# Where VectorE makes the one-hot keys two chunks ahead, in the first and third edge stage of a four-layer graph network

## The chip, the cores and the metric

The kernel runs on one core of a Trainium2 chip. Its time is the device time of one execution in microseconds (us). Before the change the median of three runs was 8964.09 us (8960.57 to 8965.57).

## The reference

Four graph layers follow each other over 12,500 nodes of 32 features and 212,500 edges that are sorted by destination. Each layer is followed by a residual sum and a layer norm. The change touches the gathers of layers 0 and 2, which are the same sum over edges with another weight around it:

```python
def _L0_gnn_ref(X, W, src_idx, dst_idx):
    agg = jax.ops.segment_sum(X[src_idx], dst_idx, num_segments=N_NODES)
    return agg @ W

def _L2_gnn_ref(x, W, b, src, dst):
    out_norm = jax.lax.rsqrt(jnp.maximum(out_deg, 1.0))    # degrees by src
    in_norm = jax.lax.rsqrt(jnp.maximum(in_deg, 1.0))      # degrees by dst
    h = x * out_norm[:, None]
    msgs = h[src]
    agg = jax.ops.segment_sum(msgs, dst, num_segments=N_NODES)
    return agg * in_norm[:, None] @ W + b

x = _layernorm(x + _L0_gnn_ref(x, L0_gnn_W, src, dst), axis=-1)
x = _layernorm(x + _L1_gnn_ref(x, ...attention and GRU..., src, dst), axis=-1)
x = _layernorm(x + _L2_gnn_ref(x, L2_gnn_W, L2_gnn_b, src, dst), axis=-1)
x = _layernorm(x + _L3_gnn_ref(x, edge_index, edge_attr_4, edge_attr_8, ...), axis=-1)
```

Layer 3 puts the eight radial numbers of each edge through two small dense layers with silu. That part does not depend on x.

## The kernel before

The program is a row of stages with a barrier between them: for each layer an edge stage (gather the source row of each edge and form running sums), a short border stage, and a node stage. `edge_stage_plain` is the edge stage of layer 0 (the first) and of layer 2 (the third). The attention layer's edge stage, which lies between them, and the tensor product's at the end are other functions.

An edge stage holds 128 x 1664 edges, 1664 to a partition. They are taken in 52 chunks of J = 32 columns, in a loop of PAIRS = 26 passes with two turns each, so that b = 0 and b = 1 name the two buffers; the text calls turn s the one in which chunk s is scanned. A chunk's rows come in two ways. The first J - k columns are gathered by GpSimd, one indirect DMA to a column (L315 to L326). The last k columns (k = 5 in the first stage, 6 in the third) are looked up by TensorE: VectorE makes a one-hot matrix from the keys of the chunk (`make_picks`, L272, ten comparisons at L276 into `picks`), TensorE multiplies it with a table that is split into three bf16 parts, 30 matmuls to a column (`product`, L284, L294), and VectorE masks and sums each result (`take` L308, `put` L312). The column products use 5 PSUM banks in the first stage and 4 in the third. TensorE waits for a bank's last `take` (`used`) before it writes it again.

VectorE's turn s is, in order: wait until the store of chunk s - 1 has landed (`buf_free`, L600), make the mask for chunk s + 1 (L282), take and put the columns of chunk s + 1, make the keys of chunk s + 2 (L626), wait for the gathered rows of chunk s (L627), scan them in 32 instructions (L347), carry the last column over (L349), and raise `scanned`. In the first stage the taking is interleaved with four groups of one-hot matrices (L619, L621) from which TensorE counts the nodes' degrees (L671). These use two buffers, so group q waits until TensorE has counted group q - 2 (`oh_used`, L616).

TensorE's order in turn s of the first stage is the k products of chunk s + 1, then the four counts of chunk s. In the third stage it computes layer 3's radial layers (L377, L367) in four steps per turn, with the six products of chunk s + 1 spread among them as 1, 2, 1, 2. ScalarE applies the silu (L409, L395) and issues the stores and loads of that part.

SyncE's queue in turn s is: wait for the keys made of chunk s (`picks_made`, L513), load the key values of chunk s + 2 (L515, issued at L241), wait for the rows of chunk s, load the indices of chunk s + 2 (L517), wait for `scanned` of chunk s and store it (L520). Because it works in this order, the key values of chunk s + 2 are asked for right behind the store of chunk s - 1. GpSimd begins the gathers of chunk s + 2 when the store of chunk s has landed.

Of the kernel before, what the change touches and what calls it, by code (L numbers as in the profile page):

```python
# [105 lines left out]
def bcast(ap, axis, count):  # L106

    ap = ap.unsqueeze(axis)
    return ap.broadcast_to([count if k == axis else n for k, n in enumerate(ap.shape)])
# [233 lines left out]
def scan_rows(nc, g, dve, i, b, buf, carry, width):  # L343

    cont = g.cont[:, chunk_cols(i, b)]
    for f in range(width):
        nc.vector.tensor_tensor_scan(buf[:, b, :, f], cont, buf[:, b, :, f], carry[:, f:f + 1], ALU.mult, ALU.add)  # L347
    dve.drain()
    nc.vector.tensor_copy(carry[:, 0:width], buf[:, b, J - 1, :])  # L349
# [77 lines left out]
def edge_stage_plain(nc, g, name, table, rows, k, banks, weights=None):  # L427
# [6 lines left out]
    with ExitStack() as ph:  # L434
# [4 lines left out]
        col = Columns(nc, g, sb, name, table, k, D, banks)  # L439
# [28 lines left out]
        with nc.Block() as block:  # L468
# [61 lines left out]
            def _(dve):  # L530
# [66 lines left out]
                    col.put(buf[:, 0, J - k + c, :], c)  # L597
                with dve.Fori(0, PAIRS) as i:
                    for b in range(2):
                        dve.wait_ge(s.buf_free[1 - b], 16 * i + (16 + 16 * b))  # L600
                        col.make_mask(dve, i + b, 1 - b)
                        dve.drain()
                        if not first:
                            for c in range(k):
                                col.take(dve, i + b, 1 - b, c)
                                if c:
                                    col.put(buf[:, 1 - b, J - k + c - 1, :], c - 1)
                                dve.drain()
                            col.put(buf[:, 1 - b, J - 1, :], k - 1)
                        if first:  # L610
                            for q in range(J // OH):
                                h = q % 2
                                mine = range(q * k // (J // OH), (q + 1) * k // (J // OH))
                                for c in mine:
                                    col.take(dve, i + b, 1 - b, c)
                                dve.wait_ge(oh_used[h], i * (J // OH) + (b * (J // OH) + q) // 2 + 1)  # L616
                                cols = bass.ds(i * (2 * J) + (b * J + q * OH), OH)
                                for e in range(2):
                                    nc.vector.tensor_tensor(onehot_hi[:, h, e], bcast(iota_ps[:, 0:NP_], 1, OH),  # L619
                                                            bcast(hi[:, e, cols], 2, NP_), ALU.is_equal)  # L620
                                    nc.vector.tensor_tensor(onehot_lo[:, h, e], bcast(iota_ps[:, 0:NC_], 1, OH),  # L621
                                                            bcast(lo[:, e, cols], 2, NC_), ALU.is_equal)
                                dve.drain().then_inc(oh_made[h], 1)  # L623
                                for c in mine:
                                    col.put(buf[:, 1 - b, J - k + c, :], c)
                        col.make_picks(dve, i + 1, b)  # L626
                        dve.wait_ge(s.rows_in[b], (16 * (J - k)) * i + 16 * (J - k))  # L627
                        scan_rows(nc, g, dve, i, b, buf, g.carry, D)
                        dve.drain().then_inc(s.scanned[b], 1)
# [1288 lines left out]
```

## Time and profile before

| | us |
|---|---|
| median of three runs | 8964.09 |
| lowest, highest | 8960.57, 8965.57 |
| the profiled execution's own time | 8966.39 |
| its span | 8964.6 |

| engine | busy us (share of the span) |
|---|---|
| TensorE, matmul (PE) | 6515.4 (73%) |
| TensorE, weight load (PEld) | 4397.4 (49%) |
| VectorE (DVE) | 5939.1 (66%) |
| ScalarE (ACT) | 2083.3 (23%) |
| GpSimd (POOL) | 6171.5 (69%) |

A table like this averages over stages with different limits. The first edge stage runs to about 2070 us, the attention layer's from about 2410 to 4080 us, the third from about 4400 to 6400 us, the tensor product's from about 6600 to 8760 us. The page's chain of waits covers only the last 2% of the span, so the limits of the first and third stage have to be read from the waits and the order of time within one turn. In the rows, "idle before" is what an engine waited just ahead of the instruction, and the arrow names what released it. "issue" means that the profile shows no releaser. SPq and ACTq are DMA issues by SyncE and ScalarE.

### The profile page before, as it was taken

Reading aid. Unit: us, or ns where it says so; the run is one execution under the profiler, and the core shown is the slowest. Engines: PE = TensorE matmul, PEld = TensorE weight load, DVE = VectorE, ACT = ScalarE, POOL = GpSimd, SP = SyncE. Lnnn points to the kernel's source line nnn. Section 1 sums busy time; section 2 is a strip of 40 time slices with the busy share of each in tenths; the row PEclk is TensorE's granted clock in tenths of the full one; section 3 lists DMA queues with packets and bytes.
Section 4 is the critical chain, followed back from the end, with each engine's and each line's share of the span. In section 5 each row is a group of like instructions: output and inputs, shape, how many; then the busy total and the mean of one; then the engine's idle time right before and its main releaser. Section 6 shows DMA issues by size and latency. Waiting matters only on the chain. (4 is left out here: it accounts for less than half of the span.)

```text
span 8964.6 us, 107266 instructions
## 1 busy us (share of the span) xinstructions
PE 6515.4 (73%) x35352; PEld 4397.4 (49%) x35352; DVE 5939.1 (66%) x11177; ACT 2083.3 (23%) x4742; POOL 6171.5 (69%) x6293
## 2 busy tenths in 40 slices
PE   4777777773298888895699999999546666666663
PEld 3555555552165555554455555555334554455442
DVE  6888888884198888886433344433357887788774
ACT  0000000000144444443211111111124333433341
POOL 5666666665677777775466666666577777777775
PEclk9888888885699999997799999999755555555555
DMA  1111111111033332332222222222222222222221
GB/s 53 31 31 31 31 31 31 31 31 37 20 95 94 94 94 88 91 93 86 54 60 58 62 62 62 62 58 59 53 46 49 52 54 49 49 52 54 49 49 31
DMA packets 330305, 496.62 MB, mean 55 GB/s; under 512 B 144989, under 2 KB 289887, under 8 KB 312383
## 3 DMA queue, kind: packets, MB, share of 16 engines
q0 software_dynamic: 200992, 112.85, 7.8%
q10 hardware_dynamic: 32760, 214.49, 7.2%
q1 hardware_dynamic: 96510, 168.78, 6.5%
q8 instruction: 18, 0.29, 0.0%
q14 instruction: 25, 0.20, 0.0%
HBM read 229.67 MB, written 266.00 MB: 55 GB/s over the span
## 5 line engine op out<-in xcount | busy, mean ns | idle before, releaser
L294 PE MATMUL ps<-e_col_parts,e_col_picks 125*128 125x320 bf16 (+1 forms) x27030 | 4153.0, 318 | 747.5 <-ACT e_col_parts L264 298.1
L294 PEld LDWEIGHTS ps<-e_col_parts,e_col_picks 125*128 125x128 bf16 x27030 | 2736.5, 102 | 2232.0 <-issue 921.6
L1657 POOL DMA_INDIRECT e_gat<-x,idx x1664 | 1712.8, 1029 | 522.5 <-issue 506.8
L1694 PE MATMUL ps<-w3p,e_h 65*128 65x256 f32 x3328 | 1457.9, 639 | 795.7 <-DVEq L1769 754.0
L325 POOL DMA_INDIRECT e_rows<-table,idx x1352 | 1303.1, 964 | 774.7 <-issue 728.0
L325 POOL DMA_INDIRECT e_rows<-in_x,idx x1404 | 1357.7, 967 | 668.9 <-issue 668.9
L1694 PEld LDWEIGHTS ps<-w3p,e_h 65*128 65x128 f32 x3328 | 1094.3, 334 | 1158.7 <-DVEq L1769 833.6
L1100 POOL DMA_INDIRECT e_gat<-table,idx x1352 | 1303.6, 964 | 443.2 <-issue 410.8
L308 DVE TENSOR_TENSOR e_col_masked<-ps,e_col_mask 128x320 f32<-128x320 f32 (+1 forms) x901 | 445.5, 499 | 1102.1 <-PE ps L294 1085.4
L1770 DVE TENSOR_REDUCE e_red<-e_prod 128x384 f32<-128x3072 f32 x208 | 697.4, 3353 | 24.7
L347 DVE TENSOR_TENSOR_SCAN e_rows<-cont,carry,e_rows 128x32 f32<-128x32 f32 x3328 | 620.3, 267 | 31.5 <-issue 31.5
L619 DVE TENSOR_TENSOR e_onehot_hi<-ps,e_hi 128x1000 bf16<-128x1000 f32 x416 | 495.3, 1191 | 168.7 <-PE ps L671 168.7
L671 PE MATMUL ps<-e_onehot_lo,e_onehot_hi 128*125 128x100 bf16 x3328 | 294.8, 260 | 371.9 <-DVEq L623 371.9
L276 DVE TENSOR_SCALAR e_col_picks<-e_col_keys,key_of 125x768 bf16<-125x768 f16 (+1 forms) x1620 | 548.8, 410 | 8.8 <-issue 5.2
L1714 ACT ACTIVATE e_cv<-e_gat,e_sh 128x24 f32<-128x24 f32 x1664 | 517.8, 311 | 0.0
L1256 DVE TENSOR_TENSOR_SCAN e_msg<-ps,e_msg 128x1024 f32<-128x1024 f32 x208 | 474.7, 2282 | 8.9 <-issue 6.9
L875 POOL DMA_INDIRECT n_agg<-rows,n_nidx x400 | 387.1, 968 | 133.9 <-issue 119.5
L1713 ACT ACTIVATE e_fac<-e_gat,e_sh 128x8 f32<-128x8 f32 x1664 | 475.3, 286 | 0.0
L671 PEld LDWEIGHTS ps<-e_onehot_lo,e_onehot_hi 128*125 128x125 bf16 x3328 | 281.3, 178 | 385.9 <-issue 383.9
L1765 DVE TENSOR_TENSOR e_prod<-ps,e_fac 128x1536 f32<-128x1536 f32 x208 | 364.0, 1750 | 157.0 <-ACT e_cv L1714 157.0
L774 ACT ACT_TABLE_LOAD x1 | 1.3, 1283 | 1983.6 <-PEq L468 1983.6
L409 ACT ACTIVATE e_h<-ps,b 128x512 f32<-128x512 f32 x208 | 142.9, 687 | 1281.4 <-PE ps L377 1281.1
(289 smaller groups left out, 4905.1 us busy)
## 6 DMA issues: line engine op xcount, KB each, us to landing
rows<-e_acc ACTq DMA_DIRECT2D x52, 2176.0 KB
rows<-e_rows SPq DMA_DIRECT2D x104, 512.0 KB, 2.8
hidden<-e_h ACTq DMA_DIRECT2D x104, 512.0 KB, 5.2
e_h<-hidden SPq DMA_DIRECT2D x52, 1024.0 KB, 7.7
e_gat<-x,idx POOLq DMA_INDIRECT x1664
rows<-e_out ACTq DMA_DIRECT2D x52, 512.0 KB
e_rows<-in_x,idx POOLq DMA_INDIRECT x1404, 2.3
e_gat<-table,idx POOLq DMA_INDIRECT x1352
```

The source lines that it names most:

```text
L276: self.nc.vector.tensor_scalar(self.picks[:, b, t, :], self.keys[:, b, :], self.g.key_of[0:NP_, t:t + 1], None, ALU.is_equal)
L294: last = self.nc.tensor.matmul(out, self.picks[:, b, t, c * P:(c + 1) * P], self.parts[:, t, n].rearrange("p f j -> p (f j)"), start=(t == ...
L325: pool.indirect_dma_start(buf[:, b, j, :], None, table, bass.IndirectOffsetOnAxis(g.idx[:, b, j:j + 1], 0)).then_inc(s.rows_in[b], 16)
L347: nc.vector.tensor_tensor_scan(buf[:, b, :, f], cont, buf[:, b, :, f], carry[:, f:f + 1], ALU.mult, ALU.add)
L619: nc.vector.tensor_tensor(onehot_hi[:, h, e], bcast(iota_ps[:, 0:NP_], 1, OH), bcast(hi[:, e, cols], 2, NP_), ALU.is_equal)
L671: last = nc.tensor.matmul(g.ps[0:NP_, e, 0:NC_], onehot_hi[:, h, e, c, :], onehot_lo[:, h, e, c, :], start=False, stop=False)
L1100: pool.indirect_dma_start(gat[:, b, j, :], None, g.table1[:, :], bass.IndirectOffsetOnAxis(g.idx[:, b, j:j + 1], 0)).then_inc(s.rows_in[b] ...
L1657: pool.indirect_dma_start(gat[:, b, j, :], None, g.x3[:, :], bass.IndirectOffsetOnAxis(g.idx[:, b, j:j + 1], 0)).then_inc(s.rows_in[b], 16)
L1694: last = nc.tensor.matmul(g.ps[:, 4 * k + c // 2, (c % 2) * NTP:(c % 2 + 1) * NTP], h2[:, b, at:at + P], g.w3p[:, :], start=True, stop=True)
L1713: nc.scalar.mul(fac[:, b, j, 0, :], gat[:, b, j, 0:MUL], sh[:, b, j, 0:1])
L1714: last = nc.scalar.mul(cv[:, b, j], gat[:, b, j, MUL:D].rearrange("p (u i) -> p i u", i=3), sh[:, b, j, 0:1])
L1770: v.tensor_reduce(red[:, c0:c1].rearrange("p c f w -> p (c f w)"), prod[:, k].rearrange("p c f w u -> p (c f w) u"), AX.X, ALU.add)
```

## The change

In `edge_stage_plain`, the call that makes the keys of chunk s + 2 moves from behind the taking of columns to the very front of VectorE's turn, ahead of the wait for the store. Where it stood, a drain stands now. Both stages that use the function are changed.

```diff
                 with dve.Fori(0, PAIRS) as i:
                     for b in range(2):
+                        col.make_picks(dve, i + 1, b)
                         dve.wait_ge(s.buf_free[1 - b], 16 * i + (16 + 16 * b))
                         col.make_mask(dve, i + b, 1 - b)
                         dve.drain()
@@ -623,7 +624,7 @@
                                 dve.drain().then_inc(oh_made[h], 1)
                                 for c in mine:
                                     col.put(buf[:, 1 - b, J - k + c, :], c)
-                        col.make_picks(dve, i + 1, b)
+                        dve.drain()
                         dve.wait_ge(s.rows_in[b], (16 * (J - k)) * i + 16 * (J - k))
                         scan_rows(nc, g, dve, i, b, buf, g.carry, D)
                         dve.drain().then_inc(s.scanned[b], 1)
```

VectorE in the first edge stage, from the last puts of a turn to the mask of the next turn, in the kernel before. `e_col_picks` is the one-hot matrix made from the key values `e_col_keys`, `e0_col_key_in` the key values' arrival, `gathered` that of the gathered rows, `e0_buf_free` the store's landing:

```order
L312 TENSOR_REDUCE e_rows<-e_col_masked 128x32 x2
L274 ISA
L276 TENSOR_SCALAR e_col_picks<-e_col_keys,key_of 125x640 [waits e0_col_key_in0]
L276 TENSOR_SCALAR e_col_picks<-e_col_keys,key_of 125x640 x9
L627 ISA
L347 ISA [waits gathered0_0]
L347 SCALAR_TENSOR_TENSOR e_rows<-cont,carry,e_rows 128x32 x32
L349 COPY carry<-e_rows 128x32
L600 REGISTER_ALU
L282 ISA [waits e0_buf_free0]
L282 TENSOR_TENSOR e_col_mask<-low,low_of 128x50
```

The same place in the changed kernel, whose lines behind the insertion are one higher:

```order
L312 TENSOR_REDUCE e_rows<-e_col_masked 128x32 x2
L628 ISA
L347 ISA [waits gathered0_0]
L347 SCALAR_TENSOR_TENSOR e_rows<-cont,carry,e_rows 128x32 x32
L349 COPY carry<-e_rows 128x32
L276 TENSOR_SCALAR e_col_picks<-e_col_keys,key_of 125x640 [waits e0_col_key_in1]
L276 TENSOR_SCALAR e_col_picks<-e_col_keys,key_of 125x640 x9
L601 REGISTER_ALU
L282 ISA [waits e0_buf_free0]
L282 TENSOR_TENSOR e_col_mask<-low,low_of 128x50
```

The ten comparisons, with their wait for the key values, moved from ahead of the scan to behind it. They are now those of the chunk after, and the wait for the store stands behind them.

VectorE in the third edge stage, from the last column's take to the next turn's mask, in the kernel before:

```order
L308 TENSOR_TENSOR e_col_masked<-ps,e_col_mask 128x320
L312 TENSOR_REDUCE e_rows<-e_col_masked 128x32 x2
L274 ISA
L276 TENSOR_SCALAR e_col_picks<-e_col_keys,key_of 125x768 x10
L627 ISA
L347 ISA
L347 SCALAR_TENSOR_TENSOR e_rows<-cont,carry,e_rows 128x32 x32
L349 COPY carry<-e_rows 128x32
L600 REGISTER_ALU
L282 ISA
L282 TENSOR_TENSOR e_col_mask<-low,low_of 128x60
```

In the changed kernel:

```order
L308 TENSOR_TENSOR e_col_masked<-ps,e_col_mask 128x320
L312 TENSOR_REDUCE e_rows<-e_col_masked 128x32 x2
L628 ISA
L347 ISA
L347 SCALAR_TENSOR_TENSOR e_rows<-cont,carry,e_rows 128x32 x32
L349 COPY carry<-e_rows 128x32
L276 TENSOR_SCALAR e_col_picks<-e_col_keys,key_of 125x768 x10
L601 REGISTER_ALU
L282 ISA
L282 TENSOR_TENSOR e_col_mask<-low,low_of 128x60
```

Here too the scan comes up to the last puts, and the keys follow it. Nothing moved on TensorE, GpSimd, ScalarE and SyncE.

## Rows read from the trace of the kernel before

**Rows 1.** The two stages whole: length, busy us and (count) by engine, clock, DMA, GB/s.
```profile
4442.36:6399.61 1957.25, 1770.80 (x9964) 1049.03 (x9962) 773.46 (x2856) 311.69 (x432) 1244.50 (x1300) 0.94 0.24 61
151.71:2066.74 1915.03, 1426.56 (x10885) 1057.42 (x10883) 1537.40 (x3570) 0.00 (x0) 1287.49 (x1350) 0.82 0.12 30
```

**Rows 2.** Waits, first edge stage, 151.7 to 2066.7 us: us in total, times, longest.
```profile
DVE e_col_mask L282 <- DMA rows<-e_rows: 162.3, 51, 3.3
DVE e_onehot_hi L619 <- PE ps L671: 161.9, 51, 3.6
...
PE ps L294 <- DVEq L277: 116.0, 50, 2.5
```

**Rows 3.** VectorE timeline, one turn of it: start, length, line, count, [idle before <-releaser].
```profile
1005.84 3.18 DVE L276 TENSOR_SCALAR e_col_picks<-e_col_keys,key_of 125x640 bf16<-125x640 f16 x10
1009.24 5.96 DVE L347 TENSOR_TENSOR_SCAN e_rows<-cont,carry,e_rows 128x32 f32<-128x32 f32 x32 [0.22 <-issue]
1015.28 0.43 DVE L349 COPY carry<-e_rows 128x32 f32<-128x32 f32 x1
1018.84 0.21 DVE L282 TENSOR_TENSOR e_col_mask<-low,low_of 128x50 f32<-128x50 f32 x1 [3.12 <-DMA rows<-e_rows]
...
1032.91 1.20 DVE L619 TENSOR_TENSOR e_onehot_hi<-ps,e_hi 128x1000 bf16<-128x1000 f32 x1 [3.18 <-PE ps L671]
...
1046.88 6.05 DVE L347 TENSOR_TENSOR_SCAN e_rows<-cont,carry,e_rows 128x32 f32<-128x32 f32 x32 [0.44 <-issue]
```

**Rows 4.** TensorE timeline, the same turn.
```profile
1005.10 1.92 PE L671 MATMUL ps<-e_onehot_lo,e_onehot_hi 128*125 128x100 bf16 x16 [3.58 <-DVEq L623]
1009.29 22.56 PE L294 MATMUL ps<-e_col_parts,e_col_picks 125*128 125x320 bf16 x150 [2.27 <-DVEq L277]
```

**Rows 5.** GpSimd timeline, third edge stage.
```profile
5444.97 0.94 POOL L325 DMA_INDIRECT e_rows<-table,idx  x1 [0.30 <-issue]
```

**Rows 6.** Waits, third edge stage, 4442.3 to 6399.6 us.
```profile
PE ps L294 <- DVEq L277: 157.8, 50, 3.4
```

**Rows 7.** TensorE timeline, third edge stage, one turn and the next's start.
```profile
5433.61 5.91 PE L294 MATMUL ps<-e_col_parts,e_col_picks 125*128 125x320 bf16 x30 [2.97 <-DVEq L277]
5439.45 1.12 PE L377 MATMUL ps<-e_rad,w 16*128 16x512 f32 x2
...
5451.73 4.24 PE L294 MATMUL ps<-e_col_parts,e_col_picks 125*128 125x320 bf16 x30
...
5467.41 1.12 PE L377 MATMUL ps<-e_rad,w 16*128 16x512 f32 x2
5471.79 5.64 PE L294 MATMUL ps<-e_col_parts,e_col_picks 125*128 125x320 bf16 x30 [3.25 <-DVEq L277]
```

**Rows 8.** One microsecond of the third edge stage, with the granted clock.
```profile
5435.00:5436.00 1.00, 1.00 (x6) 0.55 (x4) 1.00 (x7) 0.00 (x0) 0.69 (x2) 0.50 0.48 139
```

**Rows 9.** SyncE's DMA issues, first edge stage, the turn of rows 3.
```profile
1015.91 0.35 SPq L520 DMA_DIRECT2D rows<-e_rows  x1
1016.94 0.28 SPq L241 DMA_DIRECT2D e_col_keys<-keys  x1
1017.52 0.33 SPq L517 DMA_DIRECT2D idx<-in_src_cols  x1
```

**Rows 10.** DMA issues, 900 to 1200 us: count, KB each, median us to landing.
```profile
rows<-e_rows SPq DMA_DIRECT2D x8, 512.0 KB, 2.8
e_rows<-in_x,idx POOLq DMA_INDIRECT x217, 2.3
...
idx<-in_src_cols SPq DMA_DIRECT2D x8, 16.0 KB, 3.3
```

**Rows 11.** One-microsecond stretches behind the issues of rows 9.
```profile
1019.00:1020.00 1.00, 1.00 (x9) 0.70 (x8) 0.83 (x3) 0.00 (x0) 0.56 (x1) 1.00 0.32 89
1020.00:1021.00 1.00, 1.00 (x10) 0.72 (x8) 1.00 (x2) 0.00 (x0) 0.69 (x2) 1.00 0.01 3
```

**Rows 12.** ScalarE timeline, third edge stage.
```profile
5473.65 0.69 ACT L409 ACTIVATE e_h<-ps,b 128x512 f32<-128x512 f32 x1
```

## The prediction, made before the changed kernel ran

> **What bounds the kernel now.** I first read the whole-stage windows [rows 1]. Between its first and last store (51 turns) the first edge stage takes 1915.03 us, 37.55 us a turn, and the third 1957.25 us, 38.38 us a turn. No engine is full in the first. In the third TensorE is busy 1770.80 of 1957.25 us, at a mean granted clock of 0.94. So I went on to the waits and then to one turn of each stage.
>
> First stage [rows 2]: in each turn VectorE waits 3.2 us for the store of the last chunk, then 3.2 us for TensorE to free a one-hot buffer. TensorE waits 2.3 us for the keys. The timelines show the circle [rows 3, 4]. TensorE makes the last count of a turn, to 1007.02, waits until VectorE has made the keys, then runs the 150 matmuls of the next chunk (22.56 us) and counts. Only then may VectorE begin its third one-hot group (1032.91, after 3.18 us idle), and the turn's last count follows from that. This circle is closed through the keys, so they are on the path. GpSimd is not: a gather takes 1287.49 / 1350 = 0.954 us [rows 1] with a gap of 0.30 us ahead of it [rows 5], and the 27 of a turn 33.9 us. The rest is waiting for a free buffer.
>
> Third stage [rows 6, 7]: TensorE waits 157.8 us in 50 turns, 3.16 us each, for the keys. Behind that gap the first column's 30 matmuls take 5.91 and 5.64 us, against 4.24 us for the same 30 in the middle of the turn. The granted clock beneath the first column is 0.50, that is 1.2 GHz, for most of its length [rows 8]; 4.24 us is the length at 2.4 GHz. So the wait costs twice: itself, and about 1.5 us of slow matmuls.
>
> **What is removed.** Nothing is computed less. Ten comparisons a turn (3.18 us in the first stage) move from ahead of the scan to behind it, where the wait for the store (3.12 us) stood idle [rows 3]. The drain that takes their place waits for the puts, as the one at the end of the keys did: nothing. TensorE finds its keys made a turn early, so its wait for them goes in both stages.
>
> **What is added: a wait for the key values.** Before, these had been loaded long before VectorE read them. Now VectorE wants them at once, while SyncE asks for them only behind the store. The scan's carry copy ends at 1015.71, the store is issued at 1015.91, the key load at 1016.94, the indices at 1017.52 [rows 3, 9]. When the key load lands no row shows. The store lands in 2.8 us. The upper end is the landing of the index load behind it, 1017.52 + 3.3 = 1020.8, which is 3.9 us after the issue [rows 10]. DMA traffic falls from a share of 0.32 to 0.01 at about 1020 [rows 11], so the data is through by then. I take 3.1 us, near the store's row. The shortest landing in the rows, a gather's 2.3 us, is the lower end [rows 10]. From the end of the copy it is 1.23 us more, but in every other turn SyncE issues some 0.3 us sooner; so I take 4.2 us, bounds 3.4 to 5.1. Call it K. Behind this wait stand on VectorE the keys, the mask and all the taking, and TensorE's counts wait for those. The store wait (3.12 us) lies wholly beneath it.
>
> The Trainium skill bears on this ("DMA: Bandwidth & Descriptors", Rules for kernel authors): issue a DMA early, compute, and wait on its semaphore late. The change does the opposite, and the trace agrees that nothing cheap lies between: 1.23 us to the issue. The same page's fit for one transfer, 2.0 us plus bytes over 436 GB/s (Anatomy of one DMA, for GpSimd's path), would as an estimate put the landing of these 160,000 bytes at 2.4 us. VectorE's circle would then be shorter than TensorE's below, and the total about 18 us lower than mine.
>
> **First stage, new turn.** VectorE's own work, from scan to scan 1009.24 to 1046.88 = 37.64 us, less the buffer wait 3.18, the store wait 3.12 and the keys at their old place 3.35 (3.18 and what surrounds them), is 28.0 us; with the keys at the new place 3.5 and K that is 31.5 + K [rows 3]. The neighbouring turns are about 0.1 shorter, so 31.4 + 4.2 = 35.6 us, bounds 34.8 to 36.5. TensorE's circle is 37.55 - 2.3 = 35.25 us [rows 1, 2]; it starts its products straight behind the last count, so the clock may rise sooner, which I bound at 1 us less. The turn is the greater of the two: 35.6 us, bounds 34.8 to 36.5. Gain 1.95 x 51 = 99 us, bounds 54 to 140. GpSimd with 33.9 us is still not the bound. The wait that follows the removed ones is that for the key values.
>
> **Third stage, new turn.** TensorE without the gap: from 5439.45 to the end of the radial matmuls at 5468.53 is 29.1 us, plus the first column at full clock 4.24, is 33.3 us [rows 7]. Every second turn ScalarE is late with the first silu behind its DMA issues: that ends at 5474.34 [rows 12], where TensorE would now want it at 5468.53 + 4.24 + 1.06 = 5473.8, half a microsecond. With it I take 33.7 us, bounds 33.2 to 34.5. VectorE is busy only 773.46 / 51 = 15.2 us a turn [rows 1]. Between the last take and the next first take it now has puts 1.0, scan 6.5, K 4.2, keys 3.6 and mask 0.4, about 16 us. TensorE meanwhile can fill four banks (4 x 4.24 us) and two pairs of radial matmuls (4.2 us), 21 us; about 5 us are left before it stalls. GpSimd needs 26 x (0.957 + 0.30) = 32.7 us [rows 1, 5], close but under. Gain (38.38 - 33.7) x 51 = 239 us, bounds 198 to 264.
>
> **Sum.** At each stage's two ends the keys no longer lie between the last take and the last scan, and the first ones hide: 3 us a stage, 6 us. 99 + 239 + 6 = 344 us off the profiled execution's 8966.4 us gives 8622 us. The median is 2.3 us under that execution, so against it the same change would read 8620; I give 8622.
>
> **Rivals.**
> 1. The clock does not come back in the third stage: the first column stays near 5.8 us, and only the 3.16 us wait goes, 161 us. For it: columns after the ScalarE wait could still be slow. Against it: the gap is what precedes the slow matmuls. 8966 - 99 - 161 - 6 = 8700 us.
> 2. The first stage gains nothing, because K is 6.1 us and VectorE's circle is again 37.5. For it: store, keys and indices go out within 2 us. Against it: traffic is over at 1020. 8966 - 239 - 6 = 8721 us.
> 3. The landing is short (2.3 us) and the clock rises earlier in the products: 34.8 us a turn, 140 us in the first stage, and 33.3 in the third, 259 us. 8966 - 140 - 259 - 6 = 8561 us.
> 4. Slower: the key load lands so late that VectorE's circle outgrows both gains. Place: the wait in front of the keys in the first stage, where each us of K costs 51. It decides from K = 6.1 + 245 / 51 = 10.9 us, a landing of 9.7 us. At K = 12 the first stage's turn is 43.4, 298 us lost, 245 won elsewhere: 9019 us. Against it: the index load issued behind it lands in 3.3 us.
> 5. Nothing changes, because gathers pace both stages whatever VectorE does: 8966 us. For it: GpSimd is the engine with the least slack (33.9 of 37.55). Against it: the third stage's wait for a free buffer, 1957 - 1300 x 1.257 = 323 us.
>
> **Chances.** Forecast 0.60, its own range 8590 to 8660; rival 1 0.12; rival 2 0.09; rival 3 0.12; rival 4 0.03; rival 5 0.04. Faster by over 0.2% (18 us, about what a measurement of this kernel tells from none) 0.93, within 0.2% 0.04, slower 0.03. The range leaves out rivals 4 and 5 and little else: 8550 to 8735 us.
>
> **What would show it.** In the profile after: TensorE's wait for the keys is gone in both stages; VectorE waits about 4 us ahead of the keys (the DMA of the key values), and nothing ahead of the mask; the wait for the one-hot buffer shrinks from 3.2 us to under 1; turns of 35.6 and 33.7 us; the first column of the third stage takes 4.2 us and its mean clock is above 0.97. A wait over 6 us ahead of the keys, a slow first column, or turns of 33 to 34 us in the first stage would prove a step wrong.

## The result, and the profile after

The changed kernel takes 8768.33 us (median of four runs, 8763.31 to 8776.61), against 8964.83 us before on the same chip (four runs). The ratio is 0.9785, with a 95% interval of 0.9772 to 0.9797. The change makes the kernel 2.2% faster. The time is still 146 us above the 8622 us forecast, and outside the range of 8550 to 8735 us. The profiled execution has a span of 8774.9 us, 189.7 us under that of the kernel before.

The engines' busy times in its profile:

```profile
PE 6471.2 (74%) x35352; PEld 4386.6 (50%) x35352; DVE 5940.0 (68%) x11177; ACT 2078.0 (24%) x4742; POOL 6167.8 (70%) x6293
```

VectorE, ScalarE and GpSimd are as busy as before, to within 6 us. TensorE is 44 us less busy with the same number of matmuls, so some of them ran at the higher clock. The two stages between their first and last store (51 turns each), in the columns of [rows 1]:

```profile
146.85:2012.49 1865.64, 1406.69 (x10884) 1055.80 (x10882) 1534.77 (x3570) 0.00 (x0) 1284.94 (x1350) 0.83 0.14 31
4387.16:6212.00 1824.84, 1745.44 (x9961) 1040.81 (x9959) 777.51 (x2856) 307.22 (x432) 1246.04 (x1300) 0.95 0.28 65
```

The first stage's turn is 1865.64 / 51 = 36.58 us instead of 37.55, the third's 1824.84 / 51 = 35.78 us instead of 38.38. That is 49 and 132 us; 8 us more went outside of these two stretches. The forecast had 99, 239 and 6.

The waits of the first stage (total in us, times, longest):

```profile
PE ps L672 <- DVEq L624: 453.7, 153, 3.9
DVE e_col_picks L276 <- DMA e_col_keys<-keys: 266.1, 51, 6.4
DVE e_col_mask L282 <- issue: 16.8, 51, 0.3
```

The three waits of [rows 2] are gone: VectorE's for the store (what is left ahead of the mask is 0.3 us a turn), its wait for a one-hot buffer, and TensorE's for the keys. One wait stands in their place, 266.1 us for the key values, 5.2 us a turn. TensorE's wait for VectorE's one-hot groups (L672) grew from 364.2 us (102 waits) in the same stretch before to 453.7 us (153 waits): it now waits for three groups of a turn instead of two, as it is done with its products before VectorE has them ready.

Two turns, SyncE's issues first and then VectorE:

```profile
660.22 0.36 SPq L520 DMA_DIRECT2D rows<-e_rows  x1
660.95 0.29 SPq L241 DMA_DIRECT2D e_col_keys<-keys  x1
661.63 0.34 SPq L517 DMA_DIRECT2D idx<-in_src_cols  x1
695.98 0.35 SPq L520 DMA_DIRECT2D rows<-e_rows  x1
697.00 0.28 SPq L241 DMA_DIRECT2D e_col_keys<-keys  x1
701.15 0.33 SPq L517 DMA_DIRECT2D idx<-in_src_cols  x1
```

```profile
664.57 3.19 DVE L276 TENSOR_SCALAR e_col_picks<-e_col_keys,key_of 125x640 bf16<-125x640 f16 x10 [4.59 <-DMA e_col_keys<-keys]
668.08 0.21 DVE L282 TENSOR_TENSOR e_col_mask<-low,low_of 128x50 f32<-128x50 f32 x1 [0.32 <-issue]
...
701.92 3.19 DVE L276 TENSOR_SCALAR e_col_picks<-e_col_keys,key_of 125x640 bf16<-125x640 f16 x10 [6.14 <-DMA e_col_keys<-keys]
```

The key load goes out 0.73 or 1.02 us behind the store (1.03 us in [rows 9]). The keys start 3.6 us after its issue in the first turn (660.95 to 664.57) and 4.9 us after it in the second (697.00 to 701.92). Over the 51 turns it is 4.1 us in the mean, 3.4 at least and 5.2 at most. The load goes out 1.1 us after the end of the carry copy in the mean, and 1.1 + 4.1 is the 5.2 us of the wait.

The third stage's waits:

```profile
DVE e_col_picks L276 <- DMA e_col_keys<-keys: 303.5, 51, 6.8
...
PE ps L367 <- ACT e_h L409: 54.1, 25, 2.4
```

Here VectorE waits even longer for the key values, 6.0 us a turn, and it costs nothing. But TensorE has a wait that it did not have before, 25 times 2.2 us for ScalarE's silu of the first radial layer. It decides the stage: the distances between the stores alternate, 33.2 us and 38.5 us, through all 51 turns. Every second turn is as fast as the forecast has it without a wait for ScalarE (33.3 us), and the others are no faster than before (38.4 us). The place where a long turn loses its time, TensorE first:

```profile
5345.72 4.25 PE L294 MATMUL ps<-e_col_parts,e_col_picks 125*128 125x320 bf16 x30
5349.90 1.12 PE L377 MATMUL ps<-e_rad,w 16*128 16x512 f32 x2
5353.19 2.04 PE L367 MATMUL ps<-e_h,w 128*128 128x512 f32 x2 [2.17 <-ACT e_h L409]
5355.02 10.37 PE L294 MATMUL ps<-e_col_parts,e_col_picks 125*128 125x320 bf16 x60
```

ScalarE at that place, with its DMA issues (ACTq):

```profile
5345.69 1.14 ACTq L400 DMA_DIRECT2D hidden<-e_h  x2
5347.02 3.70 ACTq L355 DMA_DIRECT2D e_rad<-in_edge_rad  x2
5351.06 1.28 ACT L409 ACT_TABLE_LOAD   x1 [5.60 <-issue]
5352.35 1.27 ACT L409 ACTIVATE e_h<-ps,b 128x512 f32<-128x512 f32 x2
```

And single microseconds behind it; the granted clock is the third number from the right:

```profile
5352.00:5353.00 1.00, 0.00 (x0) 0.00 (x0) 0.00 (x0) 0.99 (x3) 0.70 (x2) 0.69 0.51 137
5357.00:5358.00 1.00, 1.00 (x6) 0.54 (x5) 1.00 (x4) 0.00 (x0) 0.69 (x2) 0.50 0.00 0
5360.00:5361.00 1.00, 1.00 (x9) 0.72 (x8) 0.50 (x3) 0.00 (x0) 0.69 (x2) 1.00 0.11 16
```

TensorE wants the silu's result at 5351.02 (the end of L377). ScalarE has issued two stores and two radial loads, the loads taking 3.70 us, and then reloads its function table; its silu ends only at 5353.0. TensorE waits 2.17 us. The clock has then fallen to 0.50, 1.2 GHz, and the next pair of radial matmuls takes 2.04 us instead of 1.12, the next two columns 10.37 us instead of 8.31. By 5360 the clock is back. The wait (2.17 us) and the slow matmuls (0.92 and 2.06 us) make 5.2 of the 5.3 us between the two kinds of turn.

### The profile page after: what moved, and what is told of

Same layout as the page of the kernel before. It is cut to its first block and busy times, and to the rows that moved or that the text cites. A ratio compares the mean times of both kernels' runs of the same rounds, so it can differ in the third digit from the quotient of the medians.

```text
span 8774.9 us, 107370 instructions
## 1 busy us (share of the span) xinstructions
PE 6471.2 (74%) x35352; PEld 4386.6 (50%) x35352; DVE 5940.0 (68%) x11177; ACT 2078.0 (24%) x4742; POOL 6167.8 (70%) x6293
## 5 line engine op out<-in xcount | busy, mean ns | idle before, releaser
L294 PE MATMUL ps<-e_col_parts,e_col_picks 125*128 125x320 bf16 (+1 forms) x27030 | 4090.7, 315 | 463.3 <-ACT e_col_parts L264 298.3
L672 PE MATMUL ps<-e_onehot_lo,e_onehot_hi 128*125 128x100 bf16 x3328 | 312.1, 264 | 460.7 <-DVEq L624 460.7
L672 PEld LDWEIGHTS ps<-e_onehot_lo,e_onehot_hi 128*125 128x125 bf16 x3328 | 293.6, 182 | 479.6 <-issue 477.7
L622 DVE TENSOR_TENSOR e_onehot_lo<-ps,e_lo 128x800 bf16<-128x800 f32 x416 | 408.4, 982 | 0.0
```

The source lines that it names most:

```text
L294: last = self.nc.tensor.matmul(out, self.picks[:, b, t, c * P:(c + 1) * P], self.parts[:, t, n].rearrange("p f j -> p (f j)"), start=(t == ...
L672: last = nc.tensor.matmul(g.ps[0:NP_, e, 0:NC_], onehot_hi[:, h, e, c, :], onehot_lo[:, h, e, c, :], start=False, stop=False)
```

## Experiments

In all experiments the times of the kernel before were taken on the same chip. Turns are read from the distances between the stores of each run's profile.

### 1. The radial loads on SyncE

```diff
 (ScalarE)
-            act.wait_ge(r.rad_free[b], i + 1)
-            load_radial(nc, g, act, rad, r, i * (2 * J) + (b + 2) * J, b)
 (SyncE, behind the index load)
+                        if not first:
+                            sp.wait_ge(rs.rad_free[b], i + 1)
+                            load_radial(nc, g, sp, rad, rs, i * (2 * J) + (b + 2) * J, b)
```

> The changed kernel with one edit: in the third edge stage the loads of the radial inputs are issued by SyncE (behind its index load, once TensorE is done with the buffer) instead of by ScalarE. The changed kernel's third stage alternates between turns of 33.2 and 38.5 us. Theory A: the long turn comes from ScalarE's queue at the loop's end, two stores, two radial loads (3.70 us to issue) and a table load ahead of the first silu; TensorE waits 2.2 us for it and then runs some 3 us longer at the lower clock. Then every turn becomes 33.2 us, 26 x 5.3 = 138 us go: 8630 us. Rival B: the long turn is paced by something that comes round once in two turns but isn't the radial loads' issue (the gathers and the store they wait for, or the table load alone). Then the turns stay 33.2 and 38.5 us: 8768 us. Rival C: the wait shrinks but doesn't go (the stores and the table load remain, 2.4 us): a gap under 1 us, with or without a fall of the clock: 8650 to 8720 us.

Measured: 8645.12 us, ratio to before 0.9649 (0.9633 to 0.9665). Every turn of the third stage takes 33.15 to 33.33 us. The stage as a whole, and TensorE at the place that was slow:

```profile
4386.62:6081.63 1695.01, 1669.54 (x9961) 1012.43 (x9959) 777.52 (x2856) 311.00 (x431) 1246.48 (x1300) 1.00 0.31 70
```

```profile
5348.38 1.12 PE L377 MATMUL ps<-e_rad,w 16*128 16x512 f32 x2
5349.43 1.13 PE L367 MATMUL ps<-e_h,w 128*128 128x512 f32 x2
5350.39 8.31 PE L294 MATMUL ps<-e_col_parts,e_col_picks 125*128 125x320 bf16 x60
```

The mean clock is 1.00, TensorE is busy 98% of the stage, and the wait is gone. Theory A holds. Of the 138 us expected, the profile shows 130 in this stage (35.78 to 33.24 us a turn).

### 2. The key values loaded one turn earlier

```diff
                     for b in range(2):
-                        sp.wait_ge(col.s.picks_made[b], i + 1)
-                        sp.nop(nofuse=True)
-                        col.load_keys(sp, i * 2 + (b + 2), b)
                         sp.wait_ge(s.rows_in[b], (16 * (J - k)) * i + 16 * (J - k))
                         ... (index load)
+                        sp.wait_ge(col.s.picks_made[1 - b], i + (b + 1))
+                        sp.nop(nofuse=True)
+                        col.load_keys(sp, i * 2 + (b + 3), 1 - b)
                         sp.wait_ge(s.scanned[b], i + 1)
```

Chunk 2's key values are loaded ahead of the loop, and the table of keys has one row more.

> The changed kernel with one edit: SyncE loads the key values one turn earlier (those of chunk s + 3 in turn s, behind the index load), so that they have landed long before VectorE wants them. Theory A: in the first edge stage the wait for the key values (266 us in 51 turns) paces VectorE's circle of 36.6 us; without it TensorE's circle of 35.2 us is the bound: 51 x 1.4 = 70 us less, 8698 us, VectorE waiting again for the one-hot buffers. The third stage is not touched (33.2 and 38.5 us). Rival B: the gathers pace the first stage whatever VectorE does (a gap of GpSimd that only moves): the turn stays 36.6 us, 8768 us. Rival C: TensorE's clock rises earlier in the products, and the turn falls to 34 to 34.5 us, 8640 to 8665 us.

Measured: 8615.03 us (8598.1 to 8627.95), ratio 0.9620 (0.9604 to 0.9636). The first stage's turn fell to 34.16 us, further than theory A's 35.2 and into rival C's interval. In its waits the one for the one-hot buffer is back, and no wait for the key values is left:

```profile
PE ps L677 <- DVEq L629: 356.3, 102, 3.5
DVE e_onehot_hi L625 <- PE ps L677: 118.6, 51, 3.4
```

Its 150 products of a turn:

```profile
757.73 21.68 PE L294 MATMUL ps<-e_col_parts,e_col_picks 125*128 125x320 bf16 x150
```

21.68 us stand against 22.56 us in [rows 4]. The products now follow the last count without a gap. The granted clock under them is 0.50 for their first 2.3 us and then 1.00, against 4.2 us at 0.50 in the turn of [rows 4]. So A's mechanism is right (TensorE's circle is the bound) and its turn was 1.1 us too long; 0.9 of that is rival C, the earlier clock.

The third stage was expected unchanged and was not: its mean turn in the profiled execution is 34.78 us, the long turns being 34.1 to 38.5 us. The first stage's 2.42 us a turn make 123 us, so some 30 us of the 153 us by which the median fell came from the third stage (51 us in the profiled execution, the fastest of the four). This bears on the clock (last section).

### 3. The key values loaded ahead of the store

```diff
+                        sp.wait_ge(col.s.picks_made[1 - b], i + (b + 1))
+                        sp.nop(nofuse=True)
                         sp.wait_ge(s.scanned[b], i + 1)
+                        col.load_keys(sp, i * 2 + (b + 3), 1 - b)
                         sp.dma_start(rows_v[:, chunk_cols(i, b, D)], ...)
```

> The changed kernel with one edit: the key values that VectorE wants next are loaded right ahead of the store instead of right behind it, at the same moment of the turn (one chunk further on, in the other buffer, since the place in the queue is one turn earlier). In the changed kernel they land 3.6 to 4.9 us after their issue, mean 4.1. Theory A: what delays them is the 512 KB store in front of them. Then the landing is about 2.5 us, the wait of VectorE 2.5 + 0.5 = 3 us instead of 5.2, the first stage's turn meets TensorE's 35.2 us: 8698 us. Rival B: what delays them is the gathers under way (or the transfer itself). Then they land after 3.6 to 4.2 us, the wait is 4 to 4.7 us (only the 1.0 us between the two issues is won) and the turn is 35.5 to 36.1 us: 8715 to 8745 us. The third stage isn't touched in either.

Measured: 8694.88 us, ratio 0.9705 (0.9689 to 0.9721). First stage's turn 35.32 us, third stage's 35.09. SyncE's issues of one turn, VectorE's start of the keys in it, and the wait over the stage:

```profile
748.43 0.29 SPq L241 DMA_DIRECT2D e_col_keys<-keys  x1
748.90 0.36 SPq L525 DMA_DIRECT2D rows<-e_rows  x1
```

```profile
752.17 3.23 DVE L276 TENSOR_SCALAR e_col_picks<-e_col_keys,key_of 125x640 bf16<-125x640 f16 x10 [3.96 <-DMA e_col_keys<-keys]
```

```profile
DVE e_col_picks L276 <- DMA e_col_keys<-keys: 206.5, 51, 4.4
```

206.5 / 51 = 4.05 us a turn, 1.2 us less than with the keys behind the store. The load now goes out 0.9 us sooner after the copy, and that is most of it. The keys still start 3.7 us after the load's issue (748.43 to 752.17), 3.8 us in the mean. So the store in front delayed them by some 0.3 us and not by the 1.6 us of theory A, and the wait is rival B's (4 to 4.7 us). B's turn (35.5 to 36.1 us) and total (8715 to 8745 us) came out lower: with VectorE's own 31.3 us (36.58 - 5.22 in the changed kernel) a wait of 4.05 us gives 35.3 us, so B had counted the turn too long. The total alone would have spoken for A (8698 us), but in the profiled execution (8681 us, the fastest of the four) 35 us came from the third stage, which neither theory had in its account.

### 4. Both edits

The diffs of experiments 1 and 2 together.

> The changed kernel with the radial loads on SyncE and the key values loaded one turn earlier. If both theories hold and don't meet, the gains add: 8768 - 138 - 70 = 8560 us, turns of 35.2 us in the first stage and 33.2 us in the third. If the third stage then meets the gathers (32.7 us a turn and the wait for the store), its turns are 33.5 to 34 us and the total 8570 to 8600 us.

Measured: 8521.03 us (8517.62 to 8523.01), ratio to before 0.9511 (0.9495 to 0.9526). Turns of 34.14 and 33.24 us:

```profile
146.58:1887.55 1740.97, 1379.52 (x10884) 1044.57 (x10882) 1539.36 (x3570) 0.00 (x0) 1284.95 (x1350) 0.85 0.15 33
4261.58:5956.70 1695.12, 1669.57 (x9961) 1012.42 (x9959) 777.27 (x2856) 311.01 (x431) 1243.47 (x1300) 1.00 0.30 70
```

This beats the kernel before by 4.9% and the changed one by 247 us. The sum expected (8560 us) was missed by 39 us, mainly because the first stage's turn is 34.14 us and not 35.2, as in experiment 2.

### 5. The change in the third stage alone

In the first stage the keys are made last again:

```diff
+                        if not first:
                             col.make_picks(dve, i + 1, b)
                         dve.wait_ge(s.buf_free[1 - b], 16 * i + (16 + 16 * b))
 ...
+                        if not first:
                             dve.drain()
+                        else:
+                            col.make_picks(dve, i + 1, b)
```

> The keys come first in the third edge stage alone; the first stage has them last, as before the change. If the two stages' gains are independent, the first stage's turn is 37.55 us again and the third's alternates between 33.2 and 38.5 us: 8768 + 51 x 0.97 + 3 = 8820 us. If the stages' parts were coupled (clock or heat carried from one to the other), the third stage's turns would differ from 33.2 and 38.5.

Measured: 8815.31 us, ratio 0.9827 (0.9811 to 0.9843). First stage 37.52 us a turn. In the third stage the turns alternate between 33.1 and 38.4 to 38.7 us, except that five of the 25 long ones take 35.5 to 37.2 us (mean of all turns 35.56 us, against 35.78). In those five, less or none of the matmuls behind the wait ran slow. The total is the one expected for independent gains (8820 us). Whether these five turns have anything to do with the first stage isn't shown; experiments 2, 3 and 7 have such turns too.

### 6. The kernel before, with the radial loads on SyncE

The diff of experiment 1, made in the kernel before.

> The kernel before, with the radial loads issued by SyncE instead of ScalarE. Theory A: with the keys last, TensorE waits 3 us for them at the very moment ScalarE issues its transfers, so ScalarE's queue is covered: turns of 38.4 us and 8958 to 8965 us, no change over 0.2%. Rival B: ScalarE's queue already cost time in the kernel before (its turns of 39.3 us, one in four or five): then these fall to 38.1 us, 12 x 1.2 = 15 us less. So the 125 us that the same edit won in the changed kernel would be a cost that the change uncovered only under A.

Measured: 8968.19 us, ratio 0.9998 (0.9988 to 1.0007), third stage 38.38 us a turn, with the same turns of 39.4 us. Its wait for the keys is what it was in [rows 6]:

```profile
PE ps L294 <- DVEq L277: 157.3, 50, 3.4
```

Theory A holds. The same edit is worth nothing with the keys last and 130 us of the stage with the keys first. ScalarE's queue was hidden beneath the wait that the change removed.

### 7. ScalarE's loop written for two passes

```diff
-    with act.Fori(0, PAIRS) as i:
-        for n in range(2 * RSTEPS):
+    with act.Fori(0, PAIRS // 2) as j:
+        for q in range(2):
+            i = j * 2 + q
+            for n in range(2 * RSTEPS):
```

> The changed kernel with ScalarE's loop of the third stage written for two passes at a time (13 instead of 26 passes), so that every second passage has no table load (1.28 us) ahead of the first silu. The long turns have a wait of 2.17 us of TensorE for that silu and 3.1 us of slower matmuls behind it. With the wait cut to 0.9 us in every second long turn: if the granted clock falls for any such wait, that turn is 38.5 - 1.3 = 37.2 us; if a wait of 0.9 us leaves the clock up, it is 33.2 + 0.9 = 34.1 us, and the total falls by 12 or 13 x 4.4 = 55 us to 8713 us, against 8751 us in the other case.

Measured: 8713.52 us (two runs), ratio 0.9716 (0.9696 to 0.9735). ScalarE now reloads its table ahead of 13 of the first silus instead of 26, and every second long turn is 33.8 to 34.1 us. TensorE in one of them:

```profile
5250.54 1.10 PE L367 MATMUL ps<-e_h,w 128*128 128x512 f32 x2 [0.57 <-ACT e_h L411]
5251.47 8.31 PE L294 MATMUL ps<-e_col_parts,e_col_picks 125*128 125x320 bf16 x60
```

The wait is 0.5 to 0.7 us, and the pair and the columns behind it run at full speed, in all nine such turns between 4600 and 5900 us. So the short wait left the clock up, as the second case of the expectation had it. That the total is exactly the 8713 us given is in part luck. In the profiled execution the stage took 69 us less than in the changed kernel: 54 us came from twelve turns as expected, and the rest from the other long turns, of which the first takes 33.0 us and the others 35.7 to 38.6. The kernel before was also 6 us slower on this chip.

### 8. Four gathers fewer in each chunk

```diff
-            for j in range(J - k):
+            for j in range(J - k - 4):
                 pool.indirect_dma_start(buf[:, b, j, :], None, table, ...)
```

The kernel leaves these rows out of its sums. The waits for the rows count 4 gathers fewer, and the two row buffers are set to zero once.

> The changed kernel without the last 4 gathers of each chunk in both stages (23 instead of 27, and 22 instead of 26; these four columns of the rows stay zero or stale, so the output isn't the reference's). GpSimd is then done 5 us before the scan ends, and no gather is under way when the key values are loaded. Theory A: gathers under way delay the key load. Then its landing is 3.6 us in every turn (now 3.6 to 4.9), VectorE's wait 4.4 us instead of 5.2, and the first stage's turn 31.4 + 4.6 = 36.0 us instead of 36.6. Rival B: the landing of 4.1 us is the transfer's own, or that of the store and the index load. Then the wait stays 5.2 us and the turn 36.6 us. The third stage keeps 33.2 and 38.5 us in both, as its gathers don't pace it.

Measured: 8750.52 us (two runs), ratio 0.9757 (0.9738 to 0.9777). The first stage's turn is 36.04 us, the key values land 3.6 us after their issue in the mean (4.1 with all gathers, 3.9 at most against 5.2), and VectorE's wait is 242.5 / 51 = 4.75 us:

```profile
DVE e_col_picks L276 <- DMA e_col_keys<-keys: 242.5, 51, 5.2
```

Theory A: the gathers under way delay the key load. The turn is as expected and the wait 0.3 us longer. The third stage stayed at 33.2 and 38.5 us.

The DMA packets in the traces show where the time goes. The key load is 125 packets of 1,280 bytes. In the changed kernel the first starts 1.6 us after the issue and the last ends 3.8 us after it (means of 51 turns). Without the four gathers it is 1.5 and 3.3 us. In experiment 3 it is 0.9 and 3.4 us. With no store in front the first packet comes 0.5 to 0.7 us sooner, but the packets then run beside both gathers and the store, and take 2.5 us from first to last, against 2.2 us in the changed kernel and 1.9 us here. So the store in front and the traffic alongside both cost time, and the 0.3 us of experiment 3 is only what was left between them. In all three runs VectorE starts 0.3 to 0.4 us after the last packet.

### 9. Both edits and four gathers fewer

The diffs of experiments 1, 2 and 8 together.

> The kernel with radial loads on SyncE and early key loads (8521 us, turns of 34.14 and 33.24 us), without the last 4 gathers of each chunk in both stages (the output isn't the reference's). In it GpSimd never waits for over 1.0 us in the first stage, and its 27 gathers of 1.254 us are 33.9 us. Theory A: the turn of 34.14 us is TensorE's circle (150 matmuls in 21.68 us, one count, two one-hot groups of VectorE, the last count), and the gathers only fit in: the turn stays 34.0 to 34.2 us, 8515 to 8525 us. Rival B: the gathers are the bound now; then the turn falls below 33.7 us, 25 us or more in the stage. The third stage: 33.24 us in both, as TensorE is busy without a gap.

Measured: 8522.75 us (two runs), ratio 0.9514 (0.9487 to 0.9542), turns of 34.17 and 33.23 us. Theory A: in the fastest version (experiment 4) the gathers, 33.9 us of a turn, just fit in and don't set it. TensorE's circle is the first stage's bound, TensorE itself the third's.

## Why the prediction was wrong

**What bounds the kernel before.** Right, as far as the runs show: all three waits of the first stage went at once, TensorE's wait for the keys went in both, and experiment 2's turn of 34.16 us, with all 27 gathers in it, shows that these did not set the turn of 37.55.

**The new wait for the key values, the first step that failed.** The place, the reason and the queue order were right; the size K was not. Taken were 4.2 us with bounds of 3.4 to 5.1. Measured are 5.2 us from the end of the copy to the keys. The landing was mis-sized, in two parts of 0.5 us each. The first is that with no gather alongside it is 3.6 us (experiment 8), not 3.1. The forecast said that no row shows this landing, and took a figure near the store's 2.8 us and the end of the visible traffic [rows 11]. But the trace of before has the load's own packets: the last ends 3.3 us after the issue in the mean, and VectorE starts some 0.35 us after the last packet wherever it waits for it. The second part is that the gathers add 0.5 us in the mean; the longest landing is 5.2 us. The trace of before does not show that, because there GpSimd had finished its chunk about 1.2 us before the key load went out; in the changed kernel's shorter turn its last gather ends between 1.3 us before the issue and 0.7 us after it. This step cost 50 us: the first stage's turn is 36.58 instead of 35.6 us, and the forecast's own sum, 31.4 + K, gives 36.6 with the measured K.

The rule of the Trainium skill ("DMA: Bandwidth & Descriptors", Rules for kernel authors), to issue a transfer early and wait for it late, was measured: the changed kernel does the opposite, and issuing one turn earlier took 2.4 us from each first-stage turn (experiment 2). The fit in the Trainium skill ("DMA: Bandwidth & Descriptors", Anatomy of one DMA), which is for GpSimd's path, made the landing 2.4 us as an estimate; the measured 3.4 to 5.2 us of this SyncE load decide.

**TensorE's circle of 35.25 us.** Not reached by the change itself. With the wait for the key values taken away it is 34.16 us, 1.1 us less, a little beyond the 1 us that the forecast had allowed for an earlier clock.

**The third stage's 33.3 us of TensorE work, VectorE's slack of 5 us, GpSimd's 32.7 us.** Right: 33.2 us in half of the turns, and VectorE's 6 us wait there cost nothing.

**ScalarE's late silu, the step that failed most.** The forecast saw the place and the reason and gave it half a microsecond every second turn. It cost 5.3 us. The wait itself was mis-sized: it is 2.2 us. The silu's time was read from a turn in which issuing the two radial loads took 2.25 us, as ScalarE's row of the kernel before has it:

```profile
5469.77 2.25 ACTq L355 DMA_DIRECT2D e_rad<-in_edge_rad  x2
```

In the changed kernel it takes 3.6 to 3.9 us at this place in every pass. The trace of before had the longer time too, at four of its 25 places of this kind and at 14 of the 27 others, so one turn was too few to read it from. What makes the second of the two loads take 1.8 us to issue instead of 0.3 wasn't tried. The larger part, 3.0 of the 5.3 us, is matmuls at the lower clock behind this wait. The forecast had read from [rows 7, 8] that matmuls behind a gap of some 3 us are slow, and gave the new wait no such cost. At the half microsecond that it had for the wait this would have been right, as experiment 7 shows (waits of 0.5 to 0.7 us, no slow matmuls); at the real 2.2 us it was not. This step cost the third stage 106 us (35.78 against 33.7 us a turn).

**The rivals.** None came out as it was put. The clock did come back in the first column (4.25 us at 5345.72), against rival 1, and fell at another place. This is close to what rival 1 said for itself, that columns after the ScalarE wait could still be slow. Rival 2 named the right wait, which went half of the way it needed (5.2 us, between 4.2 and 6.1). The gathers don't pace the stages, against rival 5.

**Sum.** 50 + 106 us less than forecast in the stages, 2 us more at the ends, is 154 us in the profiled spans. The slow end of the range, 8735 us, lets only one term fail at a time (rival 2 alone is 8721 us), while both failed toward the slow side.

## What to carry to other kernels

When a wait is removed, list every queue that was hidden beneath it, and time each against the new moment at which it is wanted; here ScalarE's DMA issues took back half of what the third stage could win (130 of 262 us), and moving its loads to SyncE's queue returned it. A wait of TensorE is not priced by its length alone, since the matmuls behind it may run at half the clock, here 3.0 us more behind a wait of 2.2. And a duration that goes into a forecast should be read from many turns, since it can have two values in one trace. Last, an operation that is put first in a turn needs its input asked for a turn earlier as well.

## What the runs showed of the hardware that was not expected

The same gap does not always cost the same. All 25 waits of 2.1 to 2.4 us for the silu that the changed kernel's profile shows were followed by about 3.0 us of slow matmuls. In experiment 2 there are 19 waits of 2.0 to 2.2 us: four left no trace, as here, and the others cost 1.7 or about 3.0 us:

```profile
5479.09 1.10 PE L367 MATMUL ps<-e_h,w 128*128 128x512 f32 x2 [2.15 <-ACT e_h L409]
5480.02 8.32 PE L294 MATMUL ps<-e_col_parts,e_col_picks 125*128 125x320 bf16 x60
```

Experiment 5 has the changed kernel's third stage as it is, and there too two waits of 2.1 and 2.2 us left no trace. Waits of 0.5 to 0.8 us were never followed by slow matmuls (experiments 2, 3 and 7). So the length of a gap does not settle whether the clock falls: at 2.1 us both happened, in one run. What else decides it stays open. The Trainium skill ("TensorE: Matmul & The Clock Gate", HAM oscillation — how this bites in real kernels) describes a kernel in which every pass of the loop has a wait, there a DMA wait of 3 to 5 us, and starts its matmuls at the lower clock. The changed kernel's third stage agrees in every second turn, at a shorter wait of 2.2 us; experiment 1, which removes the wait, holds the clock at 1.00 over 1695 us with TensorE busy 98%.

A load of 160,000 bytes from memory to 125 partitions, issued by SyncE 0.9 us behind a 512 KB store, is seen by VectorE after 3.6 us when no gather runs beside it (3.9 at most), and after 4.1 us beside gathers (5.2 at most). Issued ahead of the store and beside gathers, it takes 3.8 us (4.1 at most). How much of that is the reading of one row by 125 partitions, and how much any SyncE load would take, wasn't tried.
